# Attention and Fourier mixing on one core: another order of the work of the last head, and another split of its tiles between VectorE and GpSimd

**Profile.** One profiled execution on the slowest core, in us unless ns is written; L12 is line 12 of the kernel. 1 busy time (PEld: TensorE's weight loads), 2 busy tenths in 40 slices (PEclk: granted clock), 3 DMA queues, 4 the chain that ended last, 5 costly groups with the idle time before them and its releaser, 6 DMA issues.

```text
span 1320.5 us, 42400 instructions
## 1 busy us (share of the span) xinstructions
PE 1262.3 (96%) x17494; PEld 813.6 (62%) x17494; DVE 1143.0 (87%) x2919; ACT 1193.3 (90%) x1496; POOL 1148.9 (87%) x720
## 2 busy tenths in 40 slices
PE   4699999999999999999999999999999999999985
PEld 2256666666666666666666666666666666666664
DVE  6888999988988988889989898988888988889855
ACT  5699999999899999998999999999999999999864
POOL 8499998998898999989899999988999989988971
PEclk9899999999999999999999999999999999999998
DMA  6732223333222333322333422233322233332001
GB/s 183 197 94 68 67 53 93 93 94 88 70 69 55 109 93 93 89 62 49 83 93 94 125 76 66 48 92 94 93 81 77 64 92 93 93 93 76 19 18 33
DMA packets 69793, 109.65 MB, mean 83 GB/s; under 512 B 11008, under 2 KB 33536, under 8 KB 69600
## 3 DMA queue, kind: packets, MB, share of 16 engines
q1 hardware_dynamic: 68960, 106.08, 30.1%
q10 hardware_dynamic: 640, 0.86, 0.3%
HBM read 53.06 MB, written 3.24 MB: 43 GB/s over the span
## 4 chain that ended last, share of the span: by engine, by line
PE 59%; POOL 21%; ACT 9%; issue 6%; DVE 3%; SPq 2%; DMA 1%; DVEq 0%; ACTq 0%; POOLq 0%
POOL PP L1036 19%; PE st L861 14%; PE pre L861 7%; PE pv L876 6%; PE pv L878 6%; PE pv L877 6%; PE aux L901 4%; PE st L843 4%; ACT PP L976 3%; PE aux L931 3%; ACT P L959 3%; PE pre L843 2%; ACT ys L1012 2%; PE aux L922 2%; PE aux L912 1%
## 5 line engine op out<-in xcount | busy, mean ns | idle before, releaser
L1036 POOL TENSOR_TENSOR PP<-P,PP 128x1024 f16<-128x1024 f32 x504 | 1061.0, 2137 | 121.2 <-ACT PP L976 118.3
L976 ACT ACTIVATE PP<-P 128x1024 f16<-128x1024 f32 x504 | 516.9, 1055 | 1.0
L1075 DVE CUSTOM_DVE_ANT_0 st<-st,toep 128x1024 f32<-128x1024 f32 x342 | 421.5, 1246 | 11.7 <-issue 10.1
L876 PEld LDWEIGHTS pv<-V,PP 128*128 128x128 f16 x4032 | 372.4, 99 | 91.4 <-issue 61.7
L876 PE MATMUL pv<-V,PP 128*128 128x65 f16 x4032 | 412.1, 193 | 4.8 <-POOL PP L1036 4.7
L877 PE MATMUL pv<-V,PP 128*128 128x64 f16 x4032 | 410.9, 193 | 0.0
L878 PE MATMUL pv<-V,PP 128*128 128x65 f16 x4032 | 409.7, 195 | 0.0
L877 PEld LDWEIGHTS pv<-V,PP 128*128 128x128 f16 x4032 | 374.2, 97 | 24.5
L878 PEld LDWEIGHTS pv<-V,PP 128*128 128x128 f16 x4032 | 374.5, 97 | 0.0
L959 ACT ACTIVATE P<-st 128x1024 f32<-128x1024 f32 x336 | 341.3, 1025 | 31.8 <-DVE st L1087 22.2
L861 PE MATMUL st<-q,k 128*128 128x512 f16 x1364 | 341.5, 380 | 6.2 <-ACT P L959 4.6
(11 more groups left out here) (187 smaller groups left out, 1402.4 us busy)
## 6 DMA issues: line engine op xcount, KB each, us to landing
toep<-brow_d SPq DMA_DIRECT2D x64, 480.0 KB, 4.7
q<-hiT SPq DMA_DIRECT2D x128, 128.0 KB, 2.4
k<-hiT SPq DMA_DIRECT2D x124, 128.0 KB, 2.3
near<-erow_d SPq DMA_DIRECT2D x64, 154.0 KB, 4.4
q<-loT SPq DMA_DIRECT2D x64, 128.0 KB, 2.4
k<-loT SPq DMA_DIRECT2D x64, 128.0 KB, 2.4
k<-far_d SPq DMA_DIRECT2D x62, 64.0 KB, 2.1
ys<-L_attn_x SPq DMA_DIRECT2D x7, 512.0 KB, 6.0
```

What stands on the lines that cost most here:

```text
L876: nc.tensor.matmul(acc, PP[:, u % 2, j, 0, part], v[:, DH:2 * DH + 1], start=(j == 0), stop=False)
L976: nc.scalar.activation(PP[:, u % 2, j, 0, :], P32[:, a % RING, :], ACT.Copy).then_inc(ph_done, 1)
L1036: nc.gpsimd.tensor_tensor(PP[:, u % 2, j, 1, :], P32[:, a % RING, :], PP[:, u % 2, j, 0, :], ALU.subtract).then_inc(lo_done, 1)
L1075: nc.vector.tensor_tensor_reduce(out=banks[:, :], in0=banks[:, :], in1=toep[:, u % 3, 128 * tile:128 * tile + N], scale=1.0, scalar=-3.0e3 ...
```

**Timings so far.**

| | before |
|---|---|
| median of 3 runs | 1323.02 us (1322.27 to 1323.43) |
| profiled execution | 1322.31 us, span 1320.5 us |
| PE (TensorE matmul) busy | 1262.3 us, 96% of the span |
| ACT (ScalarE) busy | 1193.3 us, 90% |
| POOL (GpSimd) busy | 1148.9 us, 87% |
| DVE (VectorE) busy | 1143.0 us, 87% |
| mean granted clock of TensorE | 0.988 of full speed |

**Computes.**

```python
q = (x @ Wq) ...; k, v = split(x @ Wkv)            # x: (4, 1024, 128), 16 heads of 64
dots = einsum('bhid,bhjd->bhij', q, k) * scale + rel_bias(rel_emb, n)
attn = softmax(dots)
out = einsum('bhij,bhjd->bhid', attn, v)
attention(x) = out.reshape(b, n, h * d) @ Wo + bo

x = x + layernorm(attention(layernorm(x)))
x = x + layernorm(real(ifft(fft(layernorm(x)) @ w)) + bias)
```

**Change tried.** In the last unit, TensorE makes the scores of tiles 3, 4 and 5 and both transposes and the first output product of pair 30 ahead of the values of unit 62, where the scores stood between groups of those values before. The product of the identity with `ys` (`own`) moves from between tiles 5 and 6 of the last values to the place ahead of all of them. VectorE splits tiles 3, 5 and 7 into high and low parts instead of 1, 3, 5 and 7; tile 1 goes to ScalarE and GpSimd. The lists of ScalarE and VectorE follow that order. In the tail, `act_norm(FINAL + 1)` moves ahead of the two copies of the turned result, and the transposes of both halves of the tokens stand ahead of both halves of the products with M.

```diff
@@ -58,6 +58,8 @@
 SP_ORDER = 'TTWQKmmOX'
 SP_FIRST = {'T': 2, 'W': 1, 'Q': 1, 'K': 1, 'm': 1, 'O': 0, 'X': 0}
 LAST_U = UNITS - 1
+SPLIT = (3, 5, 7)
+WHOLE = (0, 1, 2, 4, 6)
 TAIL = NT * LAST_U
 COUNT = {'1': NT * UNITS, '2': TAIL, 'V': TAIL - NT, 'R': NT * UNITS, 'N': TAIL, 'E': TAIL,
          'H': TAIL, 'L': TAIL, 'G': 2 * LAST_U - 2, 'm': UNITS, 'q': 4 * ITERS, 'v': 2 * ITERS, 't': 2 * ITERS - 4,
@@ -538,28 +540,32 @@
             def pe_last_values(pe):
                 for j in range(3):
                     pe_pass2(pe, TAIL + j)
-                for tile in range(4):
+                pe_transpose_out(pe, 2 * ITERS - 4)
+                pe_pass2(pe, TAIL + 3)
+                pe_project_out(pe, 2 * ITERS - 4)
+                pe_pass2(pe, TAIL + 4)
+                pe_transpose_out(pe, 2 * ITERS - 3)
+                pe_pass2(pe, TAIL + 5)
+                for tile in range(2):
                     pe_values(pe, TAIL - NT + tile)
-                pe_pass2(pe, TAIL + 3)
-                pe_transpose_out(pe, 2 * ITERS - 4)
-                pe_pass2(pe, TAIL + 4)
-                pe_project_out(pe, 2 * ITERS - 4)
-                for tile in range(4, 6):
-                    pe_values(pe, TAIL - NT + tile)
-                pe_pass2(pe, TAIL + 5)
-                pe_transpose_out(pe, 2 * ITERS - 3)
-                for tile in range(6, 8):
+                pe_project_out(pe, 2 * ITERS - 3)
+                for tile in range(2, 4):
                     pe_values(pe, TAIL - NT + tile)
                 pe_pass2(pe, TAIL + 6)
-                pe_project_out(pe, 2 * ITERS - 3)
                 pe_pass2(pe, TAIL + 7)
+                for tile in range(4, 8):
+                    pe_values(pe, TAIL - NT + tile)
+                pe.wait_ge(exp_done, TAIL + 7)
+                for half in HALVES:
+                    nc.tensor.matmul(place('own', half), ident, ys[:, last_half(LAST, half), :].rearrange("p g d -> p (g d)"),
+                                     start=True, stop=False, skip_group_check=True)
                 pe.wait_ge(pv_free, 2 * LAST_U)
                 pe.wait_ge(aux_free, len(AUX))
                 for j in range(NT):
-                    if j % 2 == 0:
-                        pe.wait_ge(lo_done, TAIL + j // 2 + 1)
+                    if j in WHOLE:
+                        pe.wait_ge(lo_done, TAIL + WHOLE.index(j) + 1)
                     else:
-                        pe.wait_ge(low_dve, j // 2 + 1)
+                        pe.wait_ge(low_dve, SPLIT.index(j) + 1)
                     for tile in range(NT):
                         acc = (pv, aux)[tile // 4][:, (DH + 1) * (tile % 4):(DH + 1) * (tile % 4 + 1)]
                         part = slice(128 * tile, 128 * tile + 128)
@@ -572,12 +578,6 @@
                                                 start=False, stop=(j == NT - 1), skip_group_check=True)
                         if j == NT - 1 and tile % 4 == 3:
                             last.then_inc(pv_done, 1)
-                    if j == NT - 3:
-                        pe.wait_ge(exp_done, TAIL + 7)
-                        for half in HALVES:
-                            nc.tensor.matmul(place('own', half), ident,
-                                             ys[:, last_half(LAST, half), :].rearrange("p g d -> p (g d)"),
-                                             start=True, stop=False, skip_group_check=True)
 
             def pe_tail(pe):
                 pe_last_values(pe)
@@ -598,6 +598,7 @@
                     for g in range(4):
                         last = nc.tensor.transpose(place('x', half)[:, 128 * g:128 * g + 128], ys[:, NT + 4 * half + g, :], ident)
                     last.then_inc(xt_done, 1)
+                for turn, half in enumerate(HALVES):
                     pe.wait_ge(xt_copied, turn + 1)
                     for g in range(4):
                         last = nc.tensor.matmul(place('z', half)[:, 128 * g:128 * g + 128], xt_half[half][:, 128 * g:128 * g + 128],
@@ -627,37 +628,38 @@
                 act.wait_ge(near_done, TAIL + j + 1)
                 src = scores(('2', TAIL + j))[:, :]
                 dst = src
-                if j % 2 == 0:
-                    act.wait_ge(lo_done, TAIL + j // 2 + 1 - RING)
-                    dst = P32[:, j // 2 % RING, :]
+                if j in WHOLE:
+                    act.wait_ge(lo_done, TAIL + WHOLE.index(j) + 1 - RING)
+                    dst = P32[:, WHOLE.index(j) % RING, :]
                 nc.scalar.activation(dst, src, ACT.Exp).then_inc(exp_done, 1)
 
             def act_high_last(act, j):
                 if j == 0:
                     act.wait_ge(pv_done, 2 * (LAST_U - 1))
                 act.wait_ge(exp_done, TAIL + j + 1)
-                nc.scalar.activation(PP[:, LAST_U % 2, j, 0, :], P32[:, j // 2 % RING, :], ACT.Copy).then_inc(ph_done, 1)
+                nc.scalar.activation(PP[:, LAST_U % 2, j, 0, :], P32[:, WHOLE.index(j) % RING, :], ACT.Copy).then_inc(ph_done, 1)
 
             def act_tail(act):
                 act_exp_last(act, 0)
                 act_exp_last(act, 1)
+                act_out(act, 2 * ITERS - 4)
                 act_high_last(act, 0)
                 act_exp_last(act, 2)
                 act_exp_last(act, 3)
+                act_high_last(act, 1)
                 act_high_last(act, 2)
-                act_out(act, 2 * ITERS - 4)
+                act_out(act, 2 * ITERS - 3)
                 act_exp_last(act, 4)
+                act_exp_last(act, 5)
                 act_high_last(act, 4)
-                act_exp_last(act, 5)
-                act_out(act, 2 * ITERS - 3)
                 act_exp_last(act, 6)
                 act_high_last(act, 6)
                 act_exp_last(act, 7)
                 act_norm(act, FINAL)
                 nc.scalar.preload_act_table(ACT.Sqrt)
+                act_norm(act, FINAL + 1)
                 act_turned(act, 1)
                 act_turned(act, 0)
-                act_norm(act, FINAL + 1)
                 for turn, half in enumerate(HALVES):
                     act.wait_ge(own_done, turn + 1)
                     act_squares(act, 0, half, turn + 1)
@@ -674,12 +676,12 @@
                     act_root(act, 2, half)
 
             def dve_split_last(dve, j):
-                if j == 1:
+                if j == SPLIT[0]:
                     dve.wait_ge(pv_done, 2 * (LAST_U - 1))
                 dve.wait_ge(exp_done, TAIL + j + 1)
                 src, high = scores(('2', TAIL + j))[:, :], PP[:, LAST_U % 2, j, 0, :]
                 nc.vector.tensor_copy(high, src).then_inc(high_dve, 1)
-                dve.wait_ge(high_dve, j // 2 + 1)
+                dve.wait_ge(high_dve, SPLIT.index(j) + 1)
                 nc.vector.tensor_tensor(PP[:, LAST_U % 2, j, 1, :], src, high, ALU.subtract).then_inc(low_dve, 1)
 
             def dve_spread(dve, half, count):
@@ -707,21 +709,18 @@
                 last.then_inc(done, 1)
 
             def dve_tail(dve):
-                dve_near(dve, TAIL)
-                dve_near(dve, TAIL + 1)
-                dve_near(dve, TAIL + 2)
-                dve_split_last(dve, 1)
-                dve_near(dve, TAIL + 3)
+                for j in range(4):
+                    dve_near(dve, TAIL + j)
+                dve_out(dve, 2 * ITERS - 4)
+                dve_near(dve, TAIL + 4)
+                dve_near(dve, TAIL + 5)
+                dve_split_last(dve, 3)
+                dve_out(dve, 2 * ITERS - 3)
                 dve_values(dve, 2 * LAST_U - 2)
-                dve_near(dve, TAIL + 4)
-                dve_split_last(dve, 3)
-                dve_out(dve, 2 * ITERS - 4)
-                dve_near(dve, TAIL + 5)
                 dve_near(dve, TAIL + 6)
+                dve_near(dve, TAIL + 7)
                 dve_split_last(dve, 5)
                 dve_values(dve, 2 * LAST_U - 1)
-                dve_near(dve, TAIL + 7)
-                dve_out(dve, 2 * ITERS - 3)
                 dve_split_last(dve, 7)
                 dve_values(dve, 2 * UNITS - 2)
                 dve.wait_ge(pv_free, 2 * UNITS - 1)
@@ -747,12 +746,12 @@
                 dve_sums(dve, 2, 0, o_ready)
 
             def pool_low_last(pool, j):
-                pool.wait_ge(ph_done, TAIL + j // 2 + 1)
-                nc.gpsimd.tensor_tensor(PP[:, LAST_U % 2, j, 1, :], P32[:, j // 2 % RING, :],
+                pool.wait_ge(ph_done, TAIL + WHOLE.index(j) + 1)
+                nc.gpsimd.tensor_tensor(PP[:, LAST_U % 2, j, 1, :], P32[:, WHOLE.index(j) % RING, :],
                                         PP[:, LAST_U % 2, j, 0, :], ALU.subtract).then_inc(lo_done, 1)
 
             def pool_tail(pool):
-                for j in range(0, NT, 2):
+                for j in WHOLE:
                     pool_low_last(pool, j)
                 pool_scale(pool, FINAL)
                 pool_add(pool, FINAL - 1)
@@ -824,8 +823,8 @@
                     pe.wait_ge(low0_done, place + 1)
                 else:
                     what, a = USERS[place - 3]
```

(4 more changed lines are left out.)

**Effect.** The edit saved 0.85% of the run time.

The kernel after takes 1312.18 us (median of 4 runs, 1311.44 to 1312.46); beside it the kernel before took 1323.22 us (1322.27 to 1324.66). The ratio is 0.9915, with a 95% interval of 0.9904 to 0.9927: 11.0 us less.

A forecast was written before the change was run, and what follows sets the result against it. TensorE's fixed order was taken to set the pace of the last 55 us; 9 us saved in the dense stretch, plus tail gains of 1.0 and 0.7, made 11 us in all: 1312.0 us, range 1308.5 to 1317.0 (8 in 10).

The forecast's parts named there:

- What bounds the stretch: Last 55 us: TensorE's fixed order sets the pace; it idles at unit 62's values until 1272.70, scores 3 to 7 queued behind.
- The sum for that stretch: Unit 62's values to last product: first values about 1273.7, 16.1 us of matmuls, ending 1291.3 with 1.5 added; 9 us saved.
- The term that was mis-sized: TensorE's work from unit 62's values on: 1.5 us added for a stretch at 1.2 GHz, where products took 49 ns.
- The identity product: TensorE's dense last stretch: counted as 1.80 us of its work, within 3.5 us together with two score tiles.
- The tail: After the last products: ScalarE's 1.53 us normalising leaves the path, counted as 1.0; second transposes move into a wait, 0.7 to gain.
- The way to a slower kernel: Dense last stretch: short waits leave TensorE at 1.2 GHz through all 16 us, costing 12 to 16 us, ending near 1326.

**Why the prediction was right.**

The main cause of the 11.0 us is the order of TensorE's list in the last unit (the last head of the last batch), with the lists of ScalarE and VectorE that follow it. With that order alone put back to what it was, the place of the identity product included, and the rest of the change kept, the kernel took 1322.32 us against 1322.69 us for the kernel before (ratio 0.9998, 0.9989 to 1.0008). In its trace the stretch from the first scores of the last unit to the reciprocal behind its last products took 34.10 us, against 34.55 in the kernel before and 24.64 in the kernel after.

- **What bounds the stretch.** The prediction said that TensorE stood idle at the values of unit 62 (the products with V of the last head but one) until GpSimd's last low part was there, and that the scores of the last unit's tiles 3 to 7 queued behind it, which starved the other engines. That holds, and the wait that it names is the smaller part: 3.4 of TensorE's 7.85 us of idle time stood there, and 4.5 at two later places of its list, ahead of an output product (1.8) and ahead of the last values (2.7). In the new order all three shrank. TensorE's idle time fell from 7.85 to 0.75 us with the same 445 matmuls, and GpSimd's wait for ScalarE from 10.7 to 0.9 us. The Trainium skill, "PSUM — Partial Sum Buffer", section "Engine vs sequencer instructions", says that matmuls start and complete in program order; the trace agrees: in the old order the scores of tile 3 started at 1275.78 us, behind the waiting values, though their buffer had been read out by 1269.06.
- **The sum for that stretch.** 9 us were forecast and 9.9 measured. The first values of unit 62 were placed at 1273.7 us; counted from the same start as in the trace before they came at 1274.85 - 0.98 = 1273.87. From there to the end of the last products 16.1 us of matmuls were counted, and 16.5 passed, with a wait of 0.2 us for one output copy.
- **The term that was mis-sized.** 1.5 us were added for a stretch at 1.2 GHz. It did not come: the granted clock was 1.00 all the way, and the term measured 0. The first values came 0.2 us later than placed and the work took 0.4 us more than counted, so the stretch came out 0.9 us better than forecast; the tail came out 0.3 us worse. So part of the closeness of the total, 1312.0 us forecast and 1312.18 measured, is luck. The short waits on the new path, 0.2 and 0.4 us, did not bring the clock down, and a longer one did: with tile 1 split by VectorE again, TensorE waited 1.4 us, the granted clock was 0.50 between 1274 and 1276 us behind that wait, and the stretch grew by 2.7 us. The Trainium skill, "TensorE: Matmul & The Clock Gate", section "What's actually happening", tells of two rates, 1.2 GHz by default and 2.4 GHz that activity releases; the rows at 0.50 and 1.00 agree.
- **How the 9.9 us divide.** 7.1 us are idle time and 2.8 us are matmuls that run at full clock. The clock is not the main cause: with the idle time ahead of the values of unit 62 filled by products that nobody reads, in the old order, the first of the two slow places ran at 1.00, the whole stretch was only 1.45 us shorter, and the time stayed at 1323.14 us (ratio 1.000, 0.9991 to 1.0010). The second slow place, in the last values, stayed; no run took it away alone.
- **The division of tiles.** The prediction gave it no price. In the old order it makes 0.45 us of difference in the traces. In the new order it is worth more, because tile 4's scores would wait for VectorE to free the buffer of tile 1: with four tiles split by VectorE again, and the new order kept, the kernel took 1313.56 us (ratio 0.9928), and its trace shows 2.7 us more in the stretch. So 7.2 of the 9.9 us come from the order without the new division.
- **The identity product.** The product of the identity with `ys` was counted as 1.80 us of work wherever it stands. Put back into the last values, it left 0.7 us of waiting ahead of them that it had covered, and the stretch was 0.93 us longer in that trace; the time, 1312.96 us, can't be told from that of the kernel after.
- **The tail.** 1.0 us was counted for ScalarE's normalising, which leaves the path, and 0.7 for the transposes of the second half, which move ahead of the first half's products with M; the tail shrank by 1.37 us. From the first reciprocal to the first square, ScalarE's part, it went from 4.20 to 3.24 us, so 0.96. From there to the last sums it went from 12.08 to 11.69, so 0.39 and not 0.7: the second transposes now stand ahead of the first products, which therefore end later (7.1 us behind the first square, against 6.3 before), and ScalarE waits for the first half's sums where it had waited for the second's. The row shows that wait, 1.3 us in the kernel after:

```profile
1302.94 0.31 ACT L624 ACTIVATE PP<-ys 128x128 f32<-128x128 f32 x1 [1.32 <-DVE ys L707]
```

- **The way to a slower kernel.** A clock at 1.2 GHz through the whole dense stretch, ending near 1326 us, did not come. Its price of 12 to 16 us is not what the prediction's own figures give: 384 products at 49 for 31 ns are 7 us more, and the other 4.1 us of work, at most doubled, 4 more, so about 11.

What stays open: TensorE's, ScalarE's and VectorE's orders were undone together, so their shares are not known apart. The two tail changes were told apart by the trace alone, and the times do not confirm their gain: with the old order put back and the new tail kept, the traced tail was 1.47 us shorter than before, but the times, 1322.32 against 1322.69 us, can't be told apart.

**What to carry to other kernels.**

Where an engine with a fixed list waits for a slower one at the end of a kernel, look behind the waiting instruction for work whose inputs are ready and whose results feed the others, and put it first: here the new order was worth 7.2 us of a 34.6 us stretch, and 9.5 with one split less on VectorE. Count the engine's remaining matmuls behind the wait, at the pitch that the trace shows, to price it; and check each buffer that the earlier work needs, since one late release (1.4 us, with a slow clock behind it) costs 2.7 us of it. Filling the wait with products that nobody reads, only to keep the clock, brought nothing that the times show.

**What the runs showed of the hardware.**

The start of the kernel, which no variant touches, differs between executions by more than the tail's whole gain. The clock granted between 40 and 60 us was 0.87 in the profiled execution of the kernel before and 0.74 in that with filled idle time:

```profile
40.00:60.00 20.00, 14.32 (x57) 4.47 (x57) 15.53 (x42) 13.35 (x16) 7.66 (x4) 0.87 0.82 227
```

```profile
40.00:60.00 20.00, 14.83 (x50) 4.36 (x50) 13.80 (x38) 11.63 (x14) 5.78 (x3) 0.74 0.78 215
```

The second reached the last unit 2.02 us later. The six traced executions fall in line: at 0.87 and 0.88 the last unit began at 1265.74 and 1265.98 us, at 0.77 at 1266.72, and at 0.74 between 1267.46 and 1267.76. So changes of a few microseconds at the end are read from the trace between fixed instructions. Why the clock differs there was not tried.

The clock also did not fall at the same place for the same wait. With the old order put back and the new division kept, TensorE waited 1.57 and 1.82 us ahead of the values of unit 62, as in the kernel before (1.58 and 1.82, with 0.50 granted between 1274 and 1276 us), and its clock stayed at 1.00 behind that wait; it fell later, behind a wait of 2.71 us:

```profile
1274.00:1276.00 2.00, 1.50 (x49) 1.50 (x50) 0.00 (x0) 0.00 (x0) 2.00 (x2) 1.00 0.00 0
...
1284.00:1286.00 2.00, 2.00 (x34) 1.72 (x32) 0.00 (x0) 0.00 (x0) 2.00 (x2) 0.50 0.00 0
```
